# Ternary feed-forward stage: row scale worked out from variance and reciprocal root, applied in one pass

**Trace summary.** How to read it: one execution, slowest core, us unless ns; L and a number is a source line. 1 busy time by engine, 2 the same in 40 slices (tenths; PEclk the granted TensorE clock), 3 DMA queues, 4 the chain that set the end, 5 groups by cost and what they waited for, 6 DMA issues and landing times. The chain is left out here.

```text
span 4154.3 us, 63909 instructions
## 1 busy us (share of the span) xinstructions
PE 3591.4 (86%) x23104; PEld 2809.2 (68%) x23167; DVE 2390.1 (58%) x5772; ACT 2202.4 (53%) x3846; POOL 2005.3 (48%) x1823
## 2 busy tenths in 40 slices
PE   6699999996777577767999999999999599999998
PEld 5355555564555366655777777777777488888887
DVE  2577777774666577763544455445554476345554
ACT  1355555664555466654555545555555244456664
POOL 4666777740223155542433443334433365717775
PEclk9799999998888799987999999999999799999999
DMA  4455555552221211111000000000000243534442
GB/s 76 97 119 117 123 121 117 117 117 60 65 62 61 72 36 41 41 46 39 11 11 11 21 11 11 11 16 17 11 11 6 103 151 112 65 101 146 165 142 86
DMA packets 191474, 285.27 MB, mean 69 GB/s; under 512 B 24929, under 2 KB 172456, under 8 KB 182456
## 3 DMA queue, kind: packets, MB, share of 16 engines
q1 hardware_dynamic: 173800, 211.84, 20.3%
q0 software_dynamic: 17360, 69.34, 5.4%
HBM read 189.32 MB, written 93.39 MB: 68 GB/s over the span
## 5 line engine op out<-in xcount | busy, mean ns | idle before, releaser
L717 DVE CUSTOM_DVE_ANT_0 att_masked<-att_ps_s,att_mask_wide 128x512 f32<-128x512 f32 (+3 forms) x1024 | 453.4, 484 | 136.8 <-PE att_ps_s L835 109.6
L595 ACT ACTIVATE att_weights<-att_ps_t 128x512 f32<-128x512 f32 x640 | 365.4, 598 | 202.6 <-PE att_ps_t L852 201.8
L2793 ACT ACTIVATE moe_hid<-moe_ps_hid,moe_b_col 128x512 f32<-128x512 f32 x264 | 181.7, 688 | 303.6 <-PE moe_ps_hid L85 303.6
L83 PE MATMUL moe_ps_out<-moe_w_hi,moe_hid_hi 128*128 128x256 f32 x1056 | 303.0, 287 | 31.4 <-DVE moe_hid_lo L2908 31.3
L2908 DVE TENSOR_TENSOR moe_hid_lo<-moe_hid,moe_hid_hi 128x512 fp32r<-128x512 f32 x264 | 201.0, 766 | 183.1 <-ACT moe_hid_hi L2796 179.6
L85 PE MATMUL moe_ps_out<-moe_w_hi,moe_hid_lo 128*128 128x256 f32 x1056 | 299.3, 283 | 0.0
L84 PE MATMUL moe_ps_out<-moe_w_lo,moe_hid_hi 128*128 128x256 f32 x1056 | 298.6, 283 | 0.0
L850 PE MATMUL att_ps_t<-att_q_rows,att_k_rows 98*128 98x512 bf16 (+3 forms) x1024 | 278.1, 311 | 1.2 <-ACT att_weights L595 1.2
L835 PE MATMUL att_ps_s<-att_k_rows,att_q_rows 96*128 96x512 bf16 (+3 forms) x1024 | 255.0, 311 | 18.5 <-DMA att_k_rows<-att_heads 15.1
L1916 POOL TENSOR_TENSOR ssm_a_tri_hi<-ssm_triangles,ssm_a_hi 128x512 fp32r<-128x512 f32 x128 | 142.8, 1115 | 242.9 <-DVE ssm_a_lo L2177 154.3
L1407 POOL TENSOR_TENSOR ffn_sq_acc<-ffn_sq_acc,ffn_hid_sq 128x512 f32<-128x512 f32 x112 | 158.1, 1412 | 180.1 <-ACT ffn_hid_sq L1462 177.4
(11 more groups left out here) (395 smaller groups left out, 11335.0 us busy)
## 6 DMA issues: line engine op xcount, KB each, us to landing
att_heads<-att_head_split SPq DMA_DIRECT2D x64, 384.0 KB, 2.5
att_k_rows<-att_heads SPq DMA_DIRECT2D x192, 128.0 KB, 7.4
att_q_rows<-att_heads SPq DMA_DIRECT2D x32, 384.0 KB, 4.6
h<-att_h SPq DMA_DIRECT2D x16, 512.0 KB, 5.8
att_q_rows<-att_heads SPq DMA_DIRECT2D x32, 256.0 KB, 5.4
attended<-att_xb SPq DMA_DIRECT2D x16, 512.0 KB, 2.9
mlp_x<-attended SPq DMA_DIRECT2D x16, 512.0 KB, 5.8
mlp_res<-h SPq DMA_DIRECT2D x16, 512.0 KB, 5.2
```

The source lines that it names most:

```text
L83: pe.matmul(out, w_hi, x_hi, start=first, stop=False, skip_group_check=shared_bank)
L595: act.activation(weights[:, n % PT_SLOTS, :], ps_t[:, n % BANKS_T, :], ACT.Exp).then_inc(exp_done, 1)
L717: done = dve.tensor_tensor_reduce(masked[:, n % 3, at:at + size], bank[:, at:at + size], mask_wide[:, SEQ - size:SEQ], 1.0, -3.0e38, ALU.a ...
L2793: act.activation(hid[:, h % RING, :], ps_hid[:, h % RING, :], ACT.Relu, bias=b1_col[:, n % 3, k:k + 1])
```

**Old kernel.**

| what | value |
|---|---|
| median of 3 runs | 4160.19 us (4158.6 to 4165.61) |
| the profiled execution | 4156.06 us, its span 4154.3 us |
| mean granted clock of TensorE | 0.928 of full speed |
| down(k) of the stage, first to last start | 1448.1 to 1851.9 us |
| busy share of the span, PE / DVE / ACT / POOL | 86% / 58% / 53% / 48% |

**Computes.**

```python
def _layernorm(x, axis=-1, eps=1e-05):
    m = jnp.mean(x, axis=axis, keepdims=True)
    v = jnp.var(x, axis=axis, keepdims=True)
    return (x - m) / jnp.sqrt(v + eps)
...
EPS = 1e-08
def _ternary_linear(x, w):
    alpha = jnp.mean(jnp.abs(w))
    w_t = jnp.sign(w) * (jnp.abs(w) > 0.5 * alpha).astype(w.dtype)
    w_q = w + jax.lax.stop_gradient(w_t - w)
    d = x.shape[-1]
    rms = jnp.sqrt(jnp.sum(x * x, axis=-1, keepdims=True)) / jnp.sqrt(jnp.asarray(d, x.dtype))
    x_norm = x / (rms + EPS)
    return jnp.einsum('bsd,fd->bsf', x_norm, w_q)
h = jax.nn.gelu(_ternary_linear(x, w_up), approximate=False)
return _ternary_linear(h, w_down)
...
h = h + _L0_ffn_ref(_layernorm(h, axis=-1), L0_ffn_w_up, L0_ffn_w_down)
```

**Patch.** The pass that wrote `xn`, the squares of its rows on ScalarE and the scaling of their sum are gone. GpSimd works out the mean square of the normed rows as variance times the square of the reciprocal root, and its root, all at k = 1, ahead of `sq_acc` for k = 2 and of `h_rms`. VectorE multiplies the two scales and applies them in one pass over `x`, two tiles at k = 4 and two at k = 5. The load of `x` for a later sequence waits for `xr` instead of `xn`.

```diff
-    NORM_WITH = [0, 2, 5]
+    STATS_AT, APPLY_AT = 0, [4, 5]
     TURN_AT = [5, 6]
     TAKE_AT = [min(k + LOOKAHEAD, K - 1) for k in TURN_AT]
...
@@ -1362,7 +1360,7 @@
 
             def step(s, slot, first, last):
                 if not (isinstance(s, int) and s + 2 >= SEQS):
-                    wait_alone(sp, alone_sp, xn_done.sem, xn_done.at(s, TT))
+                    wait_alone(sp, alone_sp, xr_done.sem, xr_done.at(s, TT))
                     wait_alone(sp, alone_sp, x_copied.sem, x_copied.at(s, 1))
                     load_x(s + 2, slot)
                 if not first:
@@ -1386,10 +1384,12 @@
                 pool.tensor_scalar(var_eps[:, :], moments[:, :, 1], LN_EPS, None, ALU.add).then_inc(eps_added.sem, 1)
                 wait(pool, eps_added, s, 1)
                 pool.tensor_tensor(rstd[:, :], var_eps[:, :], minus_half[:, :], ALU.pow).then_inc(rstd_done.sem, 1)
+                wait(pool, rstd_done, s, 1)
+                pool.tensor_tensor(rstd_sq[:, :], rstd[:, :], rstd[:, :], ALU.mult).then_inc(rstd_squared.sem, 1)
+                wait(pool, rstd_squared, s, 1)
+                pool.tensor_tensor(x_ms[:, :], moments[:, :, 1], rstd_sq[:, :], ALU.mult).then_inc(x_ms_done.sem, 1)
 
             def rms(s):
-                wait_alone(pool, alone_pool, x_sq_done.sem, x_sq_done.at(s, TT))
-                pool.tensor_scalar(x_ms[:, :], x_sq[:, :], 1.0 / D, None, ALU.mult).then_inc(x_ms_done.sem, 1)
                 wait(pool, x_ms_done, s, 1)
                 pool.tensor_tensor(x_rms[:, :], x_ms[:, :], half[:, :], ALU.pow).then_inc(x_rms_done.sem, 1)
 
@@ -1408,10 +1408,9 @@
                                        ALU.add).then_inc(sq_added.sem, 1)
                     if k == 1 and not last:
                         norm(s + 1)
+                        rms(s + 1)
                     if k == 2 and not first:
                         hidden_rms(s - 1)
-                    if k == 4 and not last:
-                        rms(s + 1)
 
             over_steps(pool, step)
             hidden_rms(SEQS - 1)
@@ -1425,14 +1424,6 @@
                     act.wait_ge(abs_done, i)
                 act.activation(w_abs[:, :], w_raw[:, i, :], ACT.Abs, accum_out=w_sum[:, i:i + 1]).then_inc(abs_done, 1)
 
-            def squares(s):
-                for t in range(TT):
-                    wait(act, xn_done, s, t + 1)
-                    if t:
-                        wait(act, x_sq_done, s, t)
-                    act.activation(square_work[:, :], xn[:, t, :], ACT.Square,
-                                   accum_out=x_sq[:, t:t + 1]).then_inc(x_sq_done.sem, 1)
-
             def copy_x(s, slot):
 
                 x_loads.wait(act, s, slot)
@@ -1440,7 +1431,6 @@
                 act.activation(y[:, slot].rearrange("p t d -> p (t d)"), x[:, slot].rearrange("p t d -> p (t d)"),
                                ACT.Copy).then_inc(x_copied.sem, 1)
 
-            squares(0)
             copy_x(0, 0)
 
             def turn(s, slot, f):
@@ -1469,8 +1459,6 @@
                     wait(act, hid_used, s, k + 1 - RING)
                     act.activation(hid_hi[:, k % RING, :], ps_hid[:, k % PS_RING, :], ACT.Gelu).then_inc(hid_act.sem, 1)
                     square(s, slot, k)
-                    if k == 3 and not last:
-                        squares(s + 1)
                     for f in range(FB):
                         if k == TAKE_AT[f] and not last:
                             turn(s + 1, 1 - slot, f)
@@ -1495,36 +1483,36 @@
                                          scalar=limit[:, i:i + 1], in1=below[:, i, :], op0=ALU.is_gt,
                                          op1=ALU.subtract).then_inc(w_ready, 1)
 
-            def norm_part(s, slot, n):
-                if n == 0:
-                    x_loads.wait(dve, s, slot)
-                    for t in range(TT):
-                        dve.bn_stats(stats[:, t, :], x[:, slot, t, :]).then_inc(stats_done.sem, 1)
-                    wait_alone(dve, alone, stats_done.sem, stats_done.at(s, TT))
-                    for t in range(TT):
-                        dve.bn_aggr(moments[:, t, :], stats[:, t, :]).then_inc(moments_done.sem, 1)
-                if n == 1:
-                    wait(dve, rstd_done, s, 1)
-                    for t in range(TT):
-                        dve.tensor_scalar(xn[:, t, :], x[:, slot, t, :], moments[:, t, 0:1], rstd[:, t:t + 1],
-                                          ALU.subtract, ALU.mult).then_inc(xn_done.sem, 1)
-                if n == 2:
-                    wait(dve, x_rms_done, s, 1)
-                    dve.tensor_scalar(x_rms_eps[:, :], x_rms[:, :], RMS_EPS, None, ALU.add).then_inc(x_scale_part.sem, 1)
-                    wait(dve, x_scale_part, s, 1)
-                    dve.reciprocal(x_scale[:, :], x_rms_eps[:, :]).then_inc(x_scale_part.sem, 1)
-                    wait(dve, x_scale_part, s, 2)
-                    for t in range(TT):
-                        dve.tensor_scalar(xr[:, t, :], xn[:, t, :], x_scale[:, t:t + 1], None,
-                                          ALU.mult).then_inc(xr_done.sem, 1)
+            def norm_stats(s, slot):
+                x_loads.wait(dve, s, slot)
+                for t in range(TT):
+                    dve.bn_stats(stats[:, t, :], x[:, slot, t, :]).then_inc(stats_done.sem, 1)
+                wait_alone(dve, alone, stats_done.sem, stats_done.at(s, TT))
+                for t in range(TT):
+                    dve.bn_aggr(moments[:, t, :], stats[:, t, :]).then_inc(moments_done.sem, 1)
+
+            def norm_scale(s):
+                wait(dve, x_rms_done, s, 1)
+                dve.tensor_scalar(x_rms_eps[:, :], x_rms[:, :], RMS_EPS, None, ALU.add).then_inc(x_scale_part.sem, 1)
+                wait(dve, x_scale_part, s, 1)
+                dve.reciprocal(x_scale[:, :], x_rms_eps[:, :]).then_inc(x_scale_part.sem, 1)
+                wait(dve, x_scale_part, s, 2)
+                dve.tensor_tensor(scale[:, :], x_scale[:, :], rstd[:, :], ALU.mult).then_inc(x_scale_part.sem, 1)
+
+            def norm_apply(s, slot, tiles):
+                wait(dve, x_scale_part, s, 3)
+                for t in tiles:
+                    dve.tensor_scalar(xr[:, t, :], x[:, slot, t, :], moments[:, t, 0:1], scale[:, t:t + 1],
+                                      ALU.subtract, ALU.mult).then_inc(xr_done.sem, 1)
 
             def turn(s, slot, f):
                 wait(dve, turn_hi, s, f + 1)
                 dve.tensor_tensor(xT_lo[:, slot, f, :], ps_turn[:, :], xT_hi[:, slot, f, :],
                                   ALU.subtract).then_inc(turn_lo.sem, 1)
 
-            for n in range(len(NORM_WITH)):
-                norm_part(0, 0, n)
+            norm_stats(0, 0)
+            norm_scale(0)
+            norm_apply(0, 0, range(TT))
             for f in range(FB):
                 turn(0, 0, f)
 
@@ -1550,8 +1538,13 @@
                     wait(dve, hid_act, s, k + 1)
                     dve.tensor_tensor(hid_lo[:, k % RING, :], hid[:, k % RING, :], hid_hi[:, k % RING, :],
                                       ALU.subtract).then_inc(hid_split.sem, 1)
-                    if k in NORM_WITH and not last:
-                        norm_part(s + 1, 1 - slot, NORM_WITH.index(k))
+                    if k == STATS_AT and not last:
+                        norm_stats(s + 1, 1 - slot)
+                    if k in APPLY_AT and not last:
+                        n = APPLY_AT.index(k)
+                        if n == 0:
+                            norm_scale(s + 1)
+                        norm_apply(s + 1, 1 - slot, range(2 * n, 2 * n + 2))
                     if k == MEAN_AT and not first:
                         mean_squares(s - 1)
                     if k == FINISH_AT and not first:
```

More of the change, by code:

```diff
@@ L1285, in ffn_phase @@
         rstd = sb("ffn_rstd", [P, TT])
-        square_work = sb("ffn_square_work", [P, D])
-        x_sq = sb("ffn_x_sq", [P, TT])
+        rstd_sq = sb("ffn_rstd_sq", [P, TT])
         x_ms = sb("ffn_x_ms", [P, TT])
@@ L1291, in ffn_phase @@
         x_scale = sb("ffn_x_scale", [P, TT])
+        scale = sb("ffn_scale", [P, TT])
         h_ms = sb("ffn_h_ms", [P, TT])
@@ L1295, in ffn_phase @@
         h_scale = sb("ffn_h_scale", [P, TT])
-        xn = sb("ffn_xn", [P, TT, D])
         xr = sb("ffn_xr", [P, TT, D])
@@ L1321, in ffn_phase @@
         rstd_done = signal("ffn_rstd_done", 1)
-        xn_done = signal("ffn_xn_done", TT)
-        x_sq_done = signal("ffn_x_sq_done", TT)
+        rstd_squared = signal("ffn_rstd_squared", 1)
         x_ms_done = signal("ffn_x_ms_done", 1)
         x_rms_done = signal("ffn_x_rms_done", 1)
-        x_scale_part = signal("ffn_x_scale_part", 2)
+        x_scale_part = signal("ffn_x_scale_part", 3)
         xr_done = signal("ffn_xr_done", TT)
```

**Forecast.** It took no engine as full, with TensorE waiting on chains through the others. +2.1 us finish, -2.0 turn, +0.2 copy, +0.2 clock: +0.5 us a sequence, times 15, less 1.5 us, is +6 us: 4166 us, range 4145 to 4186.

**After the run.** About level: a run takes 0.18% less time than it did.

| what | before | after |
|---|---|---|
| median, 20 runs each | 4160.2 us (4154.06 to 4165.61) | 4152.85 us (4147.74 to 4156.87) |
| ratio after / before | | 0.9982, 95% interval 0.9975 to 0.9988 |
| span of the profiled execution | 4154.3 us | 4149.2 us |
| first sequence (no finish in it) | 27.89 us | 25.11 us |
| next 14 sequences, mean | 25.72 us | 25.69 us |

What follows compares the result with a forecast made beforehand.

Steps and rivals of the forecast that it cites:

- the delay of finish: GpSimd's products and power ahead of h_rms make VectorE's finish(s-1) and hid_lo of k = 4 about 2.1 us later a sequence.
- the going of the squares: On ScalarE the squares held Gelu for k = 4 until the normed rows were there; no term in the sum.
- the forecast's own sum: Per sequence: +2.1 us finish, -2.0 us way to the turn, +0.2 us copy, +0.2 us clock, giving +0.5 us.
- the other terms: Per sequence, beside finish: -2.0 us for the way to the turn, +0.2 us for the copy, +0.2 us for lower clock.
- the way from hid_lo(5) to the turn: On VectorE at k = 5 only two tiles, about 0.8 us, precede the turn: worth 2.0 us a sequence.
- a new idle stretch of 4 to 5 us ahead of down(4): TensorE idles 4 to 5 us before down(4); the lower clock behind it costs 0.2 us a sequence.
- the later store holds ScalarE's copy of x: The later store of y holds ScalarE's copy of x, and so Gelu 7: about 0.2 us a sequence.
- 1.5 us gained in the prologue: Ahead of the stage's sequences, 1.5 us is saved, taken once off the sum.

**Why the forecast was wrong.**

The main cause of the measured outcome: the change holds a gain of 0.7 to 0.8% and gives most of it back through the place of one chain on GpSimd. With only the squares of the rows taken out and all else as before, the kernel took 4121.34 us, 0.992 of before; with the whole change it took 0.9982. With the change's arithmetic, but the mean square and root of x worked out on GpSimd at k = 4 behind h_rms, as before, it took 0.9926. Moving only VectorE's tiles back did nothing (0.9981). So having x's chain at k = 1, ahead of sq_acc(2) and h_rms, costs 0.55% of the time. In the 14 full sequences nothing was left of the gain (25.69 against 25.72 us each); the gain that is left sits at the stage's two ends, where in the profiled executions the prologue took 2.2 us less, the first sequence 2.8 us and the last 1.2 us.

The step that failed is the size of the delay of finish, 2.1 us forecast and 1.0 us measured. Beside it, the going of the squares was put at nothing and is the source of the gain. Step by step:

- Forecast: GpSimd's longer chain delays h_rms and so finish by 2.1 us a sequence. The mechanism was right, the size was not, and this is the term that turned the sign. Finish started at 12.07 us into the sequence instead of 11.06, 1.0 us later. The two products had been put at 0.56 us each, from the scalar operation of the same shape, and took 0.20 us; the root of x at 1.32 us took 1.01 us, and h_rms went from 1.20 to 1.02 us. VectorE, whose operations had run beside them before, now stood idle. With 1.0 us in place of 2.1, the forecast's own sum is 0.6 us less a sequence instead of 0.5 us more: 15 times 0.6 us and 1.5 us at the start is 10.5 us faster. That this is near the measured 7.4 us is in part luck: a full sequence became 0.03 us shorter and not 0.6 us, since the other terms together gave 1.0 us where the forecast had 1.6 us, and the two ends gave more than the 1.5 us.
- Forecast: the way from hid_lo(5) to the turn shortens and is worth 2 us, so that the turn starts about where it did. It did, 0.3 us later in the mean (21.45 instead of 21.15 us), but both parts were smaller: finish came 1.0 us later, and from there to the turn 0.7 us were gained and not 2.0. TensorE's wait for xr did go, from 30.8 to 1.5 us. But xr is ready at 20.25 us of the sequence and the turn starts at 20.9 and 21.8 us in turn: it now stands behind down(5), on a TensorE that comes from the lower clock.
- Forecast: the squares only held Gelu(4), and nothing was set down for their going. This was missed. They stood in the chain rstd, xn, squares, Gelu(4), its square, sq_acc(4), x_rms, xr, turn. With them alone taken out x_rms starts 1.4 us earlier, no wait of TensorE for hid_lo or xr is longer than 1.6 us, and 25.72 us a sequence becomes 23.53.
- Forecast: a new idle stretch of 4 to 5 us ahead of down(4). Right, 4.24 us. What it costs in clock was set at 0.2 us. Behind it down(4) took 2.07 us; the kernel before took 1.21 us for it in every second sequence and some 2.0 us in the others. The granted clock of the stage was 0.93 before, 0.90 after, and 1.00 with nothing but the squares of the rows taken out. What the lower clock costs in the changed kernel was not measured by itself: ahead of the turn more of it falls than before, behind the turn less, where 4.57 us to the end of the sequence became 4.24 (4.15 at the full clock). Delaying h_rms by another 1.18 us lengthened a sequence by 1.48 us.
- Forecast: the later store holds ScalarE's copy of x. Right: the copy starts 1.0 us later in the sequence (18.3 instead of 17.3 us). Its waits went from 7.1 to 56.4 us, most of it because ScalarE comes to it earlier. What this alone costs was not measured.
- Forecast: 1.5 us gained in the prologue. It gained 2.2 us (36.6 to 34.5 us). That the first sequence would gain too, 2.8 us, was not forecast: it has no finish that could be held, and xr was ready at 19.98 us of it instead of 22.95. The last one, the same work in both kernels, gained 1.2 us, and that goes with the clock and not with work saved: from 1846.4 to 1849.8 us the kernel before had a granted clock of 0.50, the changed one 1.00 at the same place. The changed kernel with only VectorE's tiles moved back had the 0.50 again and took 24.58 us for it.

Left open: pulling h_rms ahead of the root of x, with two tiles still at k = 4, gained 0.10% with overlapping intervals, though finish came 2.4 us earlier. The scale and the tiles then met one sq_acc after the other, and TensorE's 4 us stretch moved to down(5). So the wait for h_rms is one part of what the early place costs; the sq_acc that it pushes together are another. How the 0.55% divides between them was not measured, nor was h_rms first with all four tiles at k = 5.

**What to carry to other kernels.**

When work goes away from one engine, follow every chain that ran through it to its end; here the cheap part (small squares on ScalarE) was in the chain that set the next sequence's start, and taking out the expensive part (a VectorE pass over four tiles) beside it gave nothing that could be measured. On an engine that works in order, put what a later stage waits for ahead of what is only needed later, and move a chain to an earlier place only if nothing waits behind it. Time a small operation from a row in which the neighbour engine is as busy as it will be then.

**What the runs showed of the hardware.**

GpSimd's small operations depend on what VectorE does. With VectorE idle a product of 128x4 took 0.20 us, a power 1.01 to 1.04 us and a scalar operation of the same size 0.23 us (in the prologue); beside VectorE's passes most powers took 1.2 to 1.5 us and the scalar operation 0.56 to 0.76 us. The other way round, VectorE's x_rms_eps, 128x4, took 0.16 us with GpSimd idle and 1.24 us beside a sq_acc of 1.28 us, the product of the scales 0.16 and 1.17 us; a reciprocal of the same size took 0.18 us in all cases, and VectorE's passes of finish, with one input in PSUM, 0.48 us each beside a sq_acc. The Trainium skill, "SBUF — State Buffer", section "Who interferes with whom", says that a VectorE operation in a two-port mode and a GpSimd operation exclude each other for the whole instruction, and that a VectorE operation with two inputs in SBUF contends with a GpSimd one that reads SBUF. The traces agree for the scalar operation and the product, down to operations of four columns: both ended 0.02 to 0.03 us behind the sq_acc that they met.

TensorE's clock fell in or right behind the idle stretch of 4.24 us in all 14 full sequences of the changed kernel. In the kernel before it fell in turn behind the stretch of 3.03 us ahead of the turn (26.5 us a sequence) and behind that of 1.37 us ahead of down(4) (24.77 us). These are its rows: down(4) of a sequence of 24.77 us and of the next one, and the turn of the next one.

```profile
1720.19 0.58 PE L1600 MATMUL ffn_ps_out<-ffn_w_down,ffn_hid_hi 128*128 128x256 f32 x1 [1.37 <-DVE ffn_hid_lo L1551]
1720.57 0.41 PE L1602 MATMUL ffn_ps_out<-ffn_w_down,ffn_hid_lo 128*128 128x256 f32 x1
...
1744.96 0.39 PE L1600 MATMUL ffn_ps_out<-ffn_w_down,ffn_hid_hi 128*128 128x256 f32 x1 [1.37 <-DVE ffn_hid_lo L1551]
...
1751.08 1.12 PE L1579 MATMUL ffn_ps_turn<-ffn_ident,ffn_xr 128*128 128x128 f32 x4 [3.03 <-DVE ffn_xr L1518]
```

The same stretch of 1.37 us had the lower level behind it in one sequence and the upper level in the next. With only the squares of the rows taken out, stretches of 1.5 and 1.4 us left the clock at 1.00; with the change's arithmetic in the old places, stretches of 1.8 and 1.9 us went with 0.93. So the length of one stretch alone didn't tell. The Trainium skill, "TensorE: Matmul & The Clock Gate", section "What's actually happening", says that the gate sets the clock by how busy the engine has been lately. The trace agrees: half the rate directly behind the stretch of 4.23 us (a matmul every 0.22 us), the full rate (every 0.12 us) again one or two blocks later.
